# A recommendation tower on one core: the pairwise products read back from scratch by 6 transfers a pair of tiles in place of 15

### What is the reference?

```python
e = jnp.stack([tbl_0[ids[:, 0]], ..., tbl_25[ids[:, 25]]], axis=1)      # 2048 x 26 x 128
sd = jnp.einsum('bfd,bd->bf', e, dense)
ss = jnp.einsum('bfd,bgd->bfg', e, e)
pairs = ss[:, iu, ju]                                                   # upper triangle, 325
z = jnp.concatenate([dense, sd, pairs], axis=1)
h = jnp.concatenate([z, dense], axis=1)                                 # 607
h = jnp.maximum(h @ W_top1 + b_top1, 0.0)                               # 512
h = jnp.maximum(h @ W_top2 + b_top2, 0.0)                               # 256
y = h @ W_top3
```

### Which lines change?

In the scratch a row holds the products of one j (a quarter of the samples), 27 x 27 addresses of 64 numbers each; address 27 f + v holds vector f times vector v. Before, a transfer read the products (f, f + shift) of one shift for 26 (or 13) values of f, 28 addresses apart. Now three transfers read 104 products each, 7 addresses apart, and three read 13 each, 28 apart; together the same 351 products, in another order. SyncE hands out three, ScalarE three. The rows of `W_top1` are put in the same order on the host. In the tail, each tile's count of transfers that its split waits for falls from five to two (`TILE_DMAS`).

```diff
 def slot_blocks(V):
-    blocks = [(r * (V - 1), k, 1 + r + 4 * k, 0, V - 1) for k in range(3) for r in range(4)]
-    half = (V - 1) // 2
-    for k, (shift, first) in enumerate(((half, 0), (half, half), (half + 1, 0))):
-        blocks.append((4 * (V - 1), k, shift, first, half))
+    whole, quarter, half = V + 1, (V + 1) // 4, (V - 1) // 2
+    blocks = []
+    for k, rest in enumerate((quarter, quarter + half * whole, 2 * quarter)):
+        blocks.append((0, k, 1 + k, quarter, 4 * (V - 1)))
+        blocks.append((4 * (V - 1), k, rest, whole, half))
     return blocks
...
-            step = (V + 1) * GS
             pairs = []
-            for to, k, shift, first, rows_of in slot_blocks(V):
-                at = first * step + shift * GS
+            for to, k, first, step, rows_of in slot_blocks(V):
                 pairs.append((dots[to:to + rows_of, k].rearrange("f (j g) -> f j g", j=4),
-                              by_j[:, at:at + rows_of * step].rearrange("j (f y) -> f j y", y=step)[:, :, 0:GS]))
+                              by_j[:, first * GS:(first + rows_of * step) * GS].rearrange("j (f y) -> f j y", y=step * GS)[:, :, 0:GS]))
...
-        last_reads = sorted(zip((b[1] for b in slot_blocks(V)), range(BLOCK_DMAS)))
...
-                for to, source in diagonals_of(i)[0::2]:
+                for b in (0, 3, 4):
+                    to, source = diagonals_of(i)[b]
                     sp.dma_start(to, source).then_inc(dots_landed, DMA)
...
-            for k, b in last_reads[0::2]:
+            for b in (0, 3, 4):
                 to, source = diagonals_of(LAST)[b]
-                sp.dma_start(to, source).then_inc(last_dots_landed[k], DMA)
+                sp.dma_start(to, source).then_inc(last_dots_landed[b // 2], DMA)
...
-                for to, source in diagonals_of(i)[1::2]:
+                for b in (1, 2, 5):
+                    to, source = diagonals_of(i)[b]
                     act.dma_start(to, source).then_inc(dots_landed, DMA)
...
-            for k, b in last_reads[1::2]:
+            for b in (1, 2, 5):
                 to, source = diagonals_of(LAST)[b]
-                act.dma_start(to, source).then_inc(last_dots_landed[k], DMA)
+                act.dma_start(to, source).then_inc(last_dots_landed[b // 2], DMA)
```

More of the change, by code:

```diff
@@ L724 @@
     w1_rows = np.zeros((5, P, W1.shape[1]), W1.dtype)
-    for to, k, shift, first, rows_of in slot_blocks(V):
+    for to, k, first, step, rows_of in slot_blocks(V):
         for n in range(rows_of):
-            f = first + n
-            u, v = (f, f + shift) if f + shift < V else (f + 1, f + shift - V)
+            f, d = divmod(first + n * step, V + 1)
+            u, v = (f, f + d) if f + d < V else (f + 1, f + d - V)
             a, b = sorted((order[u], order[v]))
```

### Where does the old version spend its time?

One profiled execution on the slowest core, in us unless ns is written; L12 is line 12 of the kernel. 1 busy time (PEld: TensorE's weight loads), 2 busy tenths in 40 slices (PEclk: granted clock), 3 DMA queues, 4 the chain that ended last, 5 costly groups with the idle time before them and its releaser, 6 DMA issues.

```text
span 374.6 us, 13505 instructions
## 1 busy us (share of the span) xinstructions
PE 337.2 (90%) x6176; PEld 308.4 (82%) x6176; DVE 228.6 (61%) x162; ACT 167.2 (45%) x228; POOL 250.5 (67%) x263
## 2 busy tenths in 40 slices
PE   0768787799989999999999999999999999998696
PEld 0658666789878999989889988898898988897684
DVE  2869954996357916795367915894377816871121
ACT  2355662365334742465254642375154633565021
POOL 6878877777777777777777777777777777720000
PEclk9996999999999999999999999999999999999899
DMA  6998942757256443655257443745276534700210
GB/s 162 256 247 201 308 115 77 194 119 123 65 159 139 117 92 91 182 115 118 62 155 150 114 88 117 164 107 119 53 172 133 118 79 143 130 26 3 98 40 0
DMA packets 37540, 46.33 MB, mean 124 GB/s; under 512 B 18570, under 2 KB 30474, under 8 KB 37484
## 3 DMA queue, kind: packets, MB, share of 16 engines
q1 hardware_dynamic: 23156, 27.29, 30.2%
q0 software_dynamic: 8192, 16.79, 17.8%
q10 hardware_dynamic: 6136, 1.39, 1.8%
HBM read 38.36 MB, written 7.09 MB: 121 GB/s over the span
## 4 chain that ended last, share of the span: by engine, by line
PE 77%; DVE 9%; issue 4%; DMA 4%; ACT 3%; ACTq 1%; SPq 1%; DVEq 0%
PE look_ps L532 35%; PE gram_ps L559 12%; PE mlp_ps L578 12%; DVE onehot L427 7%; PE turn_ps L543 7%; PE mlp_ps L586 6%; ACT vecs L311 2%; DMA dots<-in_dense_t 2%; DMA rows<-in_tbl 2%; PE mlp_ps L593 1%; ACTq L342 1%; PE look_ps L663 1%; PE look_ps L696 1%; DVE w_lo L463 1%; PE mlp_ps L673 1%
## 5 line engine op out<-in xcount | busy, mean ns | idle before, releaser
L290 POOL DMA_INDIRECT rows<-in_tbl,ids_sb x256 | 249.4, 974 | 79.3 <-issue 76.3
L427 DVE TENSOR_TENSOR onehot<-ids_wide,row_ps 125x2048 fp32r<-125x2048 int32 x80 | 180.3, 2282 | 36.2 <-PE look_ps L532 35.5
L532 PE MATMUL look_ps<-onehot,table_hi 125*128 125x256 f32 x640 | 170.2, 302 | 23.5 <-DVE onehot L427 18.2
L532 PE MATMUL look_ps<-onehot,table_lo 125*128 125x256 f32 x640 | 161.6, 289 | 0.3 <-issue 0.3
L532 PEld LDWEIGHTS look_ps<-onehot,table_hi 125*128 125x128 f32 x640 | 126.1, 197 | 31.5 <-issue 24.6
L532 PEld LDWEIGHTS look_ps<-onehot,table_lo 125*128 125x128 f32 x640 | 126.5, 198 | 0.3
L311 ACT ACTIVATE vecs<-look_ps 128x256 f32<-128x256 f32 x80 | 53.5, 695 | 118.1 <-PE look_ps L532 58.2
L311 ACT ACTIVATE vecs<-turn_ps 128x512 f32<-128x512 f32 x64 | 80.4, 1256 | 37.0 <-PE turn_ps L543 37.0
L437 DVE COPY products<-gram_ps 128x432 f32<-128x432 f32 x32 | 19.4, 606 | 81.3 <-PE gram_ps L559 79.7
L559 PE MATMUL gram_ps<-vecs 128*27 128x27 f32 x4096 | 53.6, 192 | 8.1 <-issue 7.0
L559 PEld LDWEIGHTS gram_ps<-vecs 128*27 128x27 f32 x4096 | 44.0, 104 | 20.0 <-issue 11.0
(11 more groups left out here) (54 smaller groups left out, 116.8 us busy)
## 6 DMA issues: line engine op xcount, KB each, us to landing
ids_wide<-in_ids_t SPq DMA_DIRECT2D x40, 256.0 KB
bounce<-products SPq DMA_DIRECT2D x8, 864.0 KB, 4.1
rows<-in_tbl,ids_sb POOLq DMA_INDIRECT x256
rows<-in_tbl SPq DMA_DIRECT2D x6, 448.0 KB
products<-in_tbl SPq DMA_DIRECT2D x4, 448.0 KB
dots<-bounce SPq DMA_DIRECT2D x48, 26.0 KB
dots<-bounce ACTq DMA_DIRECT2D x48, 26.0 KB
dots<-in_dense_t SPq DMA_DIRECT2D x8, 128.0 KB
```

The lines of the kernel that those rows point to most:

```text
L290: nc.gpsimd.indirect_dma_start(out=rows[:, buffer, at, :], out_offset=None, in_=table[f], in_offset=bass.IndirectOffsetOnAxis(ap=ids_sb[:, ...
L427: nc.vector.tensor_tensor(onehot[:, x % ONEHOTS], ids_wide[0:TP, w % IDS_BUFFERS, x % IDS_BATCH, :].unsqueeze(1).to_broadcast([TP, M, NS]) ...
L532: last = nc.tensor.matmul(look_ps[x % 2][:], part[:, x, m, :], onehot[:, x % ONEHOTS, m, :], start=(m == 0 and part is table_hi), stop=(m ...
```

### What were the times without the change?

| | |
|---|---|
| median of 3 runs | 376.12 us |
| the profiled execution's own time | 376.4 us |
| its span in the profile | 374.6 us |
| mean granted TensorE clock, share of full speed | 0.986 |
| TensorE (PE) busy | 337.2 us, 90% |
| GpSimd (POOL) busy | 250.5 us, 67% |
| VectorE (DVE) busy | 228.6 us, 61% |
| ScalarE (ACT) busy | 167.2 us, 45% |
| shares of the chain that ended last | PE 77%, DVE 9%, issue 4%, DMA 4%, ACT 3%, ACTq 1%, SPq 1% |

### What happened to the run time?

The edit cost 0.6% of the run time.

| | before | changed |
|---|---|---|
| median of 22 runs | 377.92 us (372.75 to 383.24) | 379.81 us (375.32 to 382.01) |
| the profiled execution's own time | 376.4 us | 379.86 us |
| its span in the profile | 374.6 us | 378.1 us |
| mean granted TensorE clock | 0.986 | 0.986 |
| PE, POOL, DVE, ACT busy | 90%, 67%, 61%, 45% | 89%, 67%, 60%, 44% |

The ratio of the first comparison is 1.006, 95% interval [1.0035, 1.0085]: slower by a little, well within 2%. The ratio leaves out runs that lie more than 1.5% above the fastest of their kernel, nine of the 22 before and four of the 22 changed; over all 22 and 22 runs the means are 378.17 and 379.49 us, 1.3 us apart with an interval of 1.3 us to either side.

What follows compares the result with a forecast made beforehand. The prediction took TensorE to bound the kernel where the change acts. From 376.1 us it subtracted about 0.5 us for ScalarE's shorter bursts, with nothing from the tail, and forecast 375.5 us, range 372.0 to 378.0.

Steps and rivals of the forecast that it cites:

- the reason given: Where read-back transfers are handed out: TensorE bounds, ScalarE's burst is mostly covered; within 2% had chance 0.92.
- the base of the sum: Whole kernel: the time of the kernel before, taken as 376.1 us, from which the gain was subtracted.
- The 0.5 us that were subtracted: First seven pairs: about 0.5 us taken off the whole time for ScalarE's shorter bursts, from 0 to 1 us together.
- That removing most of ScalarE's burst gives 0 to 1 us a run: Lookup after layer 3's products: nothing gained in typical pairs, 0.2 us in one pair with a longer burst.
- That the tail has slack: Tail: 3.4 us lie between the last tile's copy and TensorE taking it, so earlier landing gives nothing.
- The feared way to the other side: Tail: 416-piece transfers take four times 4.64 us, landing 10 us late, kernel 386 us; slower by over 2% had chance 0.04.

### Why was the prediction wrong in its number, and what its steps were worth?

The prediction was 375.5 us, between 372.0 and 378.0, and no change by over 2%; the changed kernel measured 379.81 us, and 0.6% above the kernel before in the first comparison. That the time changes by less than 2% held, and for the reason given; the time itself didn't.

**The step that failed is the base of the sum, a term that was sized too low.** The sum took 376.1 us, the median of three runs, as the time of the kernel before, and subtracted 0.5 us for ScalarE's shorter bursts (which is 375.6; it was put as 375.5). Over 22 runs the kernel before has a median of 377.92 us and runs from 372.75 to 383.24; over all 86 runs of it the median is 378.90. So the base was 1.8 us too low by the first comparison and 2.8 us by all runs, and with the latter the same sum gives 378.4 us, above the range. The prediction said that the runs spread further than the change is worth, and didn't widen the range for it: the three runs it had went up to 381.46 us.

The 0.5 us that were subtracted don't show in the time either. In the first comparison the changed kernel is 0.6% slower, and over all runs (46 of it, 86 of the kernel before) it is 0.5 us slower, give or take 0.7, so that a whole time shorter by 0.5 us lies outside the interval. The traces show a gain of 0.1 to 0.4 us, in one pair of a run.

**Main cause of the measured outcome: the change takes work away that nothing waited for, and what the time then shows is, as far as the runs tell, spread.** With all read-back transfers of the first seven pairs left out the kernel took 1.0022 of the time of before [0.9977, 1.0067]. So neither 6 nor 15 transfers in these pairs cost anything that the time shows; the interval leaves room for 0.9 us. The stretch of TensorE's work in which they are handed out is, from the third pair on, 11.42 to 11.44 us long with 15 transfers, with 6 and with none, in all pairs but one of each run with 15.

**That removing most of ScalarE's burst gives 0 to 1 us a run held in the traces.** ScalarE hands its transfers out in one burst a pair. With 15 transfers, seven of them ScalarE's, one pair a run has a long burst, of 4.03 to 4.38 us, and its stretch is 0.09 to 0.44 us longer than the others; with three from ScalarE (1.23 us) it isn't. That is the whole gain seen, about 0.1% at most. The edge was tested from the other side: with all fifteen transfers on ScalarE the bursts took 6.6 to 8.1 us, the stretch grew from 11.42 to between 13.99 and 17.52 us, and the kernel took 405.5 us, 1.0702 of before. So the cover is real and ends at about 4 us: a burst of 3.46 us lengthened its stretch by nothing, one of 4.03 us by 0.09.

**That the tail has slack held.** In the tail, where the last pair's products are read back and nothing follows, TensorE takes the last tile at 368.15 us, 4.1 us after its copy is done; before it was 3.4 us.

**The feared way to the other side, that long transfers are worked off less in parallel and the tail waits for them, didn't happen.** In the tail they were handed out and copied within 4.30 us (5.06 before).
```profile
q10 hardware_dynamic: 6136, 1.39, 1.8%
```

```profile
q10 hardware_dynamic: 4472, 1.07, 1.3%
```

The Trainium skill, "DMA: Bandwidth & Descriptors", section "Why a DMA increments its semaphore by 16 and not by 1", says that a transfer from these queues runs on the largest number of engines up to 16 that divides the slowest dimension of both its sides, each of which ends with an increment of its own; for 13, 26 and 104 rows that is 13, and the packets agree.

**Where the 0.6% came from.** The two profiled executions differ by 3.5 us in three places that the change doesn't touch: 1.67 us ahead of the first write of products, 1.12 us in the last pair, where TensorE stops among its small products (0.99 and 2.44 us before, 1.64 and 2.71 after), and 0.7 us behind it, where the granted clock fell to 1.2 GHz and stayed there for longer (0.53 of full speed over the 24 products of layer 1, which took 5.29 us; 0.64 and 4.57 us before). All three move by themselves. Up to the first write all these kernels run the same operations, and it was handed out at 66.75, 65.85 and 69.18 us in three profiles of the changed kernel, at 65.08 and 68.78 in two of the kernel before, at 67.89 with the new order of addresses but still fifteen transfers, at 70.32 with no read-back and at 71.41 with all fifteen on ScalarE. The two stops together took 4.35, 3.54 and 3.36 us in the changed kernel's three profiles, 3.43 and 3.93 in the two of before, and 4.35 with that new order; the 24 products took 5.29, 4.56 and 4.12 us in the changed kernel, 4.57 and 4.56 before, and 4.56 with the new order. So the first profile of the changed kernel had the longest of its three in both.

With all 22 and 22 runs of the first comparison counted the difference is 1.3 us, with an interval of 1.3 us to either side, or 0.35% and not 0.6%. Measured again, the changed kernel was at 1.0012 [0.9972, 1.0051] and 1.0038 [0.9995, 1.0082]; the kernel before against itself at 1.0018 [0.9988, 1.0049]; the new order of addresses in fifteen transfers at 0.9956 [0.9915, 0.9998], so the addresses cost nothing that can be seen.

**What stays open.** All three ratios of the changed kernel lie above 1. A steady loss of up to about 0.3% isn't excluded. If there is one, it is not in the stretch in which the transfers are handed out; whether the place of program or data in memory moves the load phase wasn't tried.

### What carries over to other kernels?

Before cutting the number of transfers, look at what starts next on the engine that waits, not at the engine that hands them out: here ScalarE stood still for 2.6 us in a usual pair, and TensorE didn't notice until the burst passed about 4 us. Leaving the suspected work out altogether bounds at once what any better form of it can give, as closely as the runs repeat. And when a change is worth less than the spread of the runs, compare a stretch of the trace that repeats to 0.02 us, and take the base of a sum from more than three runs.

### What did the runs show of the hardware?

Handing out a transfer held ScalarE for the same time whether it was long or short: a burst of seven, of 26 rows but for one of 13, took 2.94 us, and a burst of three, of 13, 104 and 13 rows, 1.23 us, 0.42 and 0.41 us each with the gaps. The spread of the single ones (min, median, max in ns), before and after, shows nearly the same medians, for ScalarE (after the change one of three is long) and for SyncE (two of three are):

```profile
L342 ACTq DMA_DIRECT2D dots<-bounce x49: 305/402/1626, 71.7 to 324.5; - x49
...
L219 SPq DMA_DIRECT2D dots<-bounce x56: 332/380/988, 69.4 to 321.7; - x56
```

```profile
L346 ACTq DMA_DIRECT2D dots<-bounce x21: 305/400/1168, 73.3 to 324.5; - x21
...
L222 SPq DMA_DIRECT2D dots<-bounce x21: 334/374/702, 71.1 to 321.4; - x21
```

A wait of TensorE can cost more than its length: with all transfers on ScalarE, a wait of 2.35 us in the lookups of one pair was followed by a time at 1.2 GHz, and one of 2.58 us in another pair was not. The stretch in which the transfers are handed out was 15.3 us in the one and 14.0 us in the other.

TensorE's two stops among the last pair's small products have 128 products between them, each with its weight load, and stand at the same places in the order of instructions in all eight profiles; the first lasts 0.99 to 1.64 us, the second 2.17 to 2.71 us, and no buffer or copy ends them. The Trainium skill, "Runtime: NRT & Kernel Launch", section "Instruction fetch mechanics", says that an engine's instructions are refilled in blocks of 256 by transfers of their own, at a cost that is mostly hidden. 128 products and 128 loads make such a block. The traces fit: in each of the eight profiles, the first instruction behind either stop comes 1.27 to 1.48 us after a 16 KB packet of the instruction queue (49 packets a run) has ended. So a wait for instructions is the likely reason, though no run tried it; if it is, it is not hidden there.
